# State-space stage: C spread by transfers into SBUF, ten of 32 read-outs on GpSimd, two projection banks, new queue orders

### Which function is being tuned?

```python
def _L1_attn_ref(x, w_in, conv_w, conv_b, w_xproj, w_dt, b_dt, A_log, D, w_out, ln_g, ln_b):
    ...                                   # layernorm; d_inner 512, d_state 16, d_conv 4
    xz = xn @ w_in
    x_b, z = jnp.split(xz, 2, axis=-1)
    ...                                   # causal convolution of x_b over 4 tokens
    x_b = _silu(jnp.transpose(xc, (0, 2, 1)))
    A = -jnp.exp(A_log)
    x_dbl = x_b @ w_xproj
    B_mat, C_mat = jnp.split(x_dbl, 2, axis=-1)
    dt = jax.nn.softplus(x_b @ w_dt + b_dt)

    def step(h, ins):
        dt_t, B_t, C_t, x_t = ins
        A_bar = jnp.exp(dt_t[:, :, None] * A[None])
        B_bar = dt_t[:, :, None] * B_t[:, None, :]
        h = A_bar * h + B_bar * x_t[:, :, None]
        y_t = jnp.einsum('bdn,bn->bd', h, C_t)
        return (h, y_t)
    ...
    y = jnp.transpose(y, (1, 0, 2)) + D * x_b
    y = y * _silu(z)
    return y @ w_out + residual
```

### What does the change do?

C is no longer made by TensorE. The whole result of the B/C projection (`xd`, 32x512) is stored, and both B and C are spread over the lanes by transfers, C into a new double buffer `c_bc` in SBUF; the bf16 split on GpSimd, `pick` and the bank `cb` go. Ten of the 32 read-outs of a pass (the set `by_pool`) are done by GpSimd right after a drive, the other 22 stay on VectorE. The freed PSUM bank becomes a second bank for the projections. The orders in which TensorE, ScalarE, VectorE and the transfer queue take the projections, sums and loads are new.

```diff
-        xd = sb("xd", [96, S], F32)
-        xd_res = out[0:96, 0:2, :].rearrange("p q d -> p (q d)")
+        xd = sb("xd", [2 * NS, S], F32)
...
-        b_bc = sb("b_bc", [P, 2, S], F32)
+        b_bc, c_bc = sb("b_bc", [P, 2, S], F32), sb("c_bc", [P, 2, S], F32)
...
-        ya, decay, cb, pp = pb("ya", [P, IC, S]), pb("decay", [P, 2, S]), pb("cb", [P, S]), pb("pp", [P, S])
+        ya, decay, pp = pb("ya", [P, IC, S]), pb("decay", [P, 2, S]), pb("pp", [P, 2, S])
...
+            by_pool = {(0, 1), (1, 0), (2, 0), (3, 0), (3, 1), (4, 0), (6, 0), (7, 1), (8, 0), (13, 0)}
...
+                    def load_c(p):
+                        source = cur if p < NP else other
+                        if core and p > 1:
+                            reads_to(sp, (2 * p - 4, 2 * p - 3))
+                        for k in range(2):
+                            sp.dma_start(c_bc[k * HS:k * HS + HS, p % 2, :], source["bc_d"][NS + 2 * (p % NP) + k].partition_broadcast(HS)
+                                         ).then_inc(c_loaded[p % 2], 16)
...
@@ gpsimd
-                    def split_b_c(i):
-                        high = other["bc"]
...
+                    def read_out(n, half):
+
+                        if n + 2 >= U and not prologue:
+                            pool.wait_ge(t["scan_done"], IC * (n + 1))
+                        if n > 1:
+                            pool.wait_ge(c_loaded[n // 2 % 2], c_needed(n // 2))
+                        blocks = slice(2 * half, 2 * half + 2)
+                        nc.gpsimd.tensor_tensor(state[:, n % NSLOT, blocks, :], state[:, n % NSLOT, blocks, :],
+                                                c_bc[:, n // 2 % 2, :].rearrange("p (a s) -> p a s", a=1).broadcast_to([P, 2, S]), ALU.mult).then_inc(t["pool_read"], 1)
...
+                        if core:
+                            for half in range(2):
+                                if (m - 2, half) in by_pool:
+                                    read_out(m - 2, half)
                         if prologue and m == 12:
                             add_soft(0)
                             add_soft(1)
+                        if prologue and m == 13:
                             weigh(0)
                             weigh(1)
...
@@ vector
                     def read_out(n, half):
                         blocks = slice(2 * half, 2 * half + 2)
                         dve.wait_ge(t["scan_done"], IC * n + 2 * half + 2)
-                        dve.wait_ge(t["c_done"], n // 2 + 1)
+                        if n > 1:
+                            dve.wait_ge(c_loaded[n // 2 % 2], c_needed(n // 2))
                         nc.vector.tensor_tensor(state[:, n % NSLOT, blocks, :], state[:, n % NSLOT, blocks, :],
-                                                cb[:, :].rearrange("p (a s) -> p a s", a=1).broadcast_to([P, 2, S]),
-                                                ALU.mult).then_inc(t["read_ready"], 1)
+                                                c_bc[:, n // 2 % 2, :].rearrange("p (a s) -> p a s", a=1).broadcast_to([P, 2, S]), ALU.mult).then_inc(t["read_ready"], 1)
...
-                        if core:
+                        if core and (n, half) not in by_pool:
                             read_out(n, half)
...
@@ tensor
-                    def spread_c(p):
-                        if p:
-                            pe.wait_ge(t["read_ready"], 4 * p)
-                        nc.tensor.matmul(cb[:, :], pick[:, p, :], cur["bc"][:, :], start=True, stop=True).then_inc(t["c_done"], 1)
-
                     def add_half(p, half, end_group=False):
                         if not end_group:
-                            pe.wait_ge(t["read_ready"], 4 * p + 3 + half)
+                            reads_to(pe, (2 * p, 2 * p + 1), (half,))
```

More of the change, by code:

```diff
@@ L758, in mamba_stage @@
                  "dt2": sb(f"dt2_{k}", [P, 2, IC, S], F32), "dtx2": sb(f"dtx2_{k}", [P, 2, IC, S], F32),
[L759 to L760 removed]
+                 "bc_d": bc_rows_d[k]} for k in range(2)]
+        b_bc, c_bc = sb("b_bc", [P, 2, S], F32), sb("c_bc", [P, 2, S], F32)
         drive = sb("drive", [P, 2, IC, S], F32)
         state = sb("state", [P, NSLOT, IC, S], F32)
[L764 removed]
+        ya, decay, pp = pb("ya", [P, IC, S]), pb("decay", [P, 2, S]), pb("pp", [P, 2, S])
         setup = semaphores(nc, ctx, ["m_loaded", "pool_filled", "dve_filled", "act_filled"])
         weights_loaded = ctx.enter_context(nc.semaphore("weights_loaded", num=FIRST_SEMAPHORE + 2 * SOFTWARE))
[L768 to L769 removed]
+        weight_loads = [(w_in[:, :, :], w["w_in"].rearrange("(c p) n -> p c n", p=P)), (fold2[:, :], w["fold2"]),
+                 (w_x[:, :, :], w["w_xproj"].rearrange("(c p) n -> p c n", p=P)),
                  (w_dt[:, :, :], w["w_dt"].rearrange("(c p) n -> p c n", p=P)),
@@ L826, in phase, with taken_by_dve, wait_taken, reads_to @@
             ahead, epilogue = ahead_row is not None, last_row is not None
[L827 to L830, removed]
+            uses = ["T0", "T1", "I0", "I1", "I2", "I3", "C0", "C1", "C2", "C3"] if prologue else []
+            uses += ["O0"] if epilogue else []
+            uses += ["D0", "D1", "D2", "D3"] if prologue else []
+            uses += ["O1"] if epilogue else []
+            uses += ["Z0", "Z1", "X", "Z2", "Z3"] if prologue else []
+            banks = [pp[:, 0, :], pp[:, 1, :]]
             turn = {name: i for i, name in enumerate(uses)}
+            by_pool = {(0, 1), (1, 0), (2, 0), (3, 0), (3, 1), (4, 0), (6, 0), (7, 1), (8, 0), (13, 0)}
             def bank(name):
                 return banks[turn[name] % len(banks)]
+            def taken_by_dve(name):
+                return name[0] == "O"
+            def wait_taken(engine, name):
+                mine = [u for u in uses[:turn[name] + 1] if taken_by_dve(u) == taken_by_dve(name)]
+                engine.wait_ge(t["dve_taken" if taken_by_dve(name) else "act_taken"], len(mine))
+            def reads_to(engine, units, halves=(0, 1)):
+                dve_order = [(n, h) for n in range(U) for h in range(2) if (n, h) not in by_pool]
+                pool_order = [(n, h) for n in range(U) for h in range(2) if (n, h) in by_pool]
+                for sem, done in ((t["read_ready"], dve_order), (t["pool_read"], pool_order)):
+                    count = max([done.index((n, h)) + 1 for n in units for h in halves if (n, h) in done], default=0)
+                    if count:
+                        engine.wait_ge(sem, count)
+            def c_needed(p):
+                return 16 * 2 * ((p + 1) // 2 if p % 2 else p // 2)
             def has_unit(m):
@@ L884, in _ @@
                     if core:
-                        for p in range(3, NP):
-                            load_b(p)
+                        load_b(2)
+                    if ahead:
+                        sp.dma_start(x_in[:, :, :], token_major(x_d[bass.ds(ahead_row * S, S), :])).then_inc(t["x_loaded"], 16)
+                    if core:
+                        load_b(3)
+                        load_c(2)
+                        load_c(3)
+                        load_b(4)
+                        load_c(4)
+                        load_b(5)
+                        load_c(5)
+                        load_b(6)
+                        load_b(7)
+                        load_c(6)
                     if prologue:
@@ L893, in _ @@
                         spread(other["dtx2"], soft, t["dtx_ready"], t["dtx_loaded"])
-                        sp.wait_ge(t["pp_taken"], turn["X"] + 1)
-                        sp.dma_start(other["b_d"], xd[0:NS, :]).then_inc(t["b_stored"], 16)
+                        wait_taken(sp, "X")
+                        sp.dma_start(other["bc_d"], xd[:, :]).then_inc(t["b_stored"], 16)
                         sp.wait_ge(t["b_stored"], 16)
+                    if core:
+                        load_c(7)
+                    if prologue:
                         load_b(NP)
+                        load_c(NP)
                         load_b(NP + 1)
@@ L902, in _ @@
                             sp.wait_ge(b_loaded[k], 32 * (NP // 2 if core else 1))
+                        sp.wait_ge(c_loaded[0], c_needed(NP) if core else 32)
                     if epilogue:
@@ L1033, in make_base @@
                         last.then_inc(t["base_ready"], 1)
-                    takes = {4: "T0", 5: "T1", 7: "I0", 11: "I1", 13: "I2", 15: "C0", 17: "C1", 21: "C2", 22: "I3", 25: "C3",
-                             29: "D0", 32: "D1", 35: "D2", 41: "D3", 49: "X", 57: "Z0", 60: "Z1", 63: "Z2", 64: "Z3"}
+                    takes = {4: ("T0", "T1",), 6: ("I0",), 11: ("I1",), 12: ("I2",), 17: ("I3",), 18: ("C0",), 22: ("C1",), 24:
+                             ("C2",), 25: ("C3",), 31: ("D0",), 35: ("D1",), 40: ("D2",), 41: ("D3",), 48: ("Z0",), 50: ("Z1",), 56:
+                             ("X",), 57: ("Z2",), 59: ("Z3",)}
                     if fold:
                         act.wait_ge(t["fold_done"], 1)
```

(60 more changed lines are left out.)

68 lines of the change are left out of this document (22 added, 46 removed).

### Where does the old version spend its time?

How to read it: one execution, slowest core, us unless ns; L and a number is a source line. 1 busy time by engine, 2 the same in 40 slices (tenths; PEclk the granted TensorE clock), 3 DMA queues, 4 the chain that set the end, 5 groups by cost and what they waited for, 6 DMA issues and landing times. The chain is left out here.

```text
span 3199.7 us, 33534 instructions
## 1 busy us (share of the span) xinstructions
PE 2481.5 (78%) x9976; PEld 1174.0 (37%) x9976; DVE 1906.8 (60%) x3089; ACT 1251.1 (39%) x2028; POOL 1385.3 (43%) x795
## 2 busy tenths in 40 slices
PE   5888888888548999966668777776877544999994
PEld 3333334333224555532223232222322122555552
DVE  3777677767342232220689888888988954223234
ACT  1354445545232222213455564645646322222220
POOL 2112222201224555531475665756667622455552
PEclk8898989989769999978789898899988766999997
DMA  4431233330154111122230312314033025311114
GB/s 89 57 47 37 37 43 47 54 47 8 35 207 148 45 44 43 44 83 59 64 93 30 106 48 75 79 46 107 23 81 76 26 73 214 116 44 45 45 44 174
DMA packets 139893, 222.39 MB, mean 70 GB/s; under 512 B 19941, under 2 KB 102757, under 8 KB 135621
## 3 DMA queue, kind: packets, MB, share of 16 engines
q1 hardware_dynamic: 111496, 170.19, 21.1%
q0 software_dynamic: 13632, 37.24, 3.8%
q10 hardware_dynamic: 14592, 12.85, 1.2%
HBM read 117.20 MB, written 44.04 MB: 50 GB/s over the span
## 5 line engine op out<-in xcount | busy, mean ns | idle before, releaser
L1076 DVE TENSOR_TENSOR_SCAN mamba_state<-mamba_decay,mamba_drive 128x512 f32<-128x512 f32 x512 | 597.1, 1208 | 188.5 <-PEq L63 90.9
L924 POOL TENSOR_TENSOR mamba_drive<-mamba_dtx,mamba_b_bc 128x2048 f32<-128x2048 f32 x128 | 579.4, 4531 | 257.2 <-DVE mamba_state L1076 235.2
L1742 PE MATMUL moe_h<-moe_w_all,moe_xs_t 128*128 x1136 | 538.0, 597 | 0.0
L1003 ACT ACTIVATE mamba_decay<-mamba_dt,mamba_a_neg 128x512 f32<-128x512 f32 x512 | 350.3, 689 | 385.2 <-DVE mamba_state L1076 384.8
L454 DVE TENSOR_REDUCE att_negmax<-att_ring 128x1 f32<-128x512 f32 x512 | 347.4, 688 | 162.8 <-PE att_ring L582 150.8
L402 ACT ACTIVATE att_probs<-att_st 128x512 f32<-128x512 f32 x512 | 288.4, 598 | 240.5 <-PE att_st L607 121.8
L1156 PE MATMUL mamba_ya<-mamba_state,mamba_fold 128*64 128x512 f32 x1024 | 289.1, 695 | 98.2 <-DVE mamba_state L1083 91.4
L1672 POOL TENSOR_TENSOR moe_hid<-moe_up,moe_sil 128x512 f32<-128x512 f32 x142 | 179.1, 1261 | 344.6 <-issue 315.5
L1083 DVE TENSOR_TENSOR mamba_state<-mamba_state,mamba_cb 128x1024 f32<-128x1024 f32 x256 | 305.1, 1197 | 2.6 <-PE mamba_cb L1149 2.6
L1759 PE MATMUL moe_opx<-moe_w_all,moe_hid_t 128*128 x1136 | 282.2, 391 | 2.2 <-ACT moe_hid_t L1692 2.2
L607 PE MATMUL att_st<-att_q,att_k 98*128 98x512 bf16 x512 | 208.2, 410 | 76.8 <-ACT att_probs L402 40.0
(11 more groups left out here) (251 smaller groups left out, 3221.8 us busy)
## 6 DMA issues: line engine op xcount, KB each, us to landing
moe_w_all<-in_w_all SPq DMA_DIRECT2D x16, 1536.0 KB, 18.6
mamba_dt<-mamba_padded SPq DMA_DIRECT2D x32, 512.0 KB, 7.0
mamba_dtx<-mamba_expert_rows SPq DMA_DIRECT2D x32, 512.0 KB, 8.6
mamba_b_bc<-b_rows SPq DMA_DIRECT2D x128, 128.0 KB, 2.9
att_q<-att_part SPq DMA_DIRECT2D x96, 128.0 KB, 4.6
att_k<-att_part SPq DMA_DIRECT2D x96, 128.0 KB, 5.2
moe_b_all<-in_b_all SPq DMA_DIRECT2D x16, 640.0 KB, 20.7
moe_x_rows<-x_rows SPq DMA_DIRECT2D x8, 1024.0 KB, 9.2
```

The lines of the kernel that those rows point to most:

```text
L924: nc.gpsimd.tensor_tensor(drive[:, m % 2, :, :], unit_of(source["dtx2"], m), over_blocks(b_bc[:, p % 2, :]), ALU.mult).then_inc(t["drive_r ...
L1003: nc.scalar.activation(decay[:, k % 2, :], source["dt2"][:, m % 2, i, :], ACT.Exp, scale=a_neg[:, m % 2, i, m // 2 % NP:m // 2 % NP + 1]). ...
L1076: nc.vector.tensor_tensor_scan(state[:, n % NSLOT, i, :], decay[:, k % 2, :], drive[:, n % 2, i, :], 0.0, ALU.mult, ALU.add).then_inc(t["s ...
L1742: last = nc.tensor.matmul(out[:, i % 2, :], xs_t[:, i % 2, c, :], w_all[:, bass.ds(e * WE + at + c * HID, HID)], start=(c == 0), stop=(c = ...
```

### What were the times without the change?

| what | value |
|---|---|
| median of 3 runs | 3207.11 us (3199.58 to 3209.55) |
| profiled execution, its own time | 3201.51 us |
| its span | 3199.7 us |
| mean granted TensorE clock | 0.889 of full speed |
| busy over the span: PE, DVE, ACT, POOL | 2481.5, 1906.8, 1251.1, 1385.3 us |
| scans, DVE | 512, 597.1 us, 1208 ns each |
| drives, POOL | 128, 579.4 us, 4531 ns each |
| read-outs, DVE | 256, 305.1 us, 1197 ns each |
| decays, ACT | 512, 350.3 us, 689 ns each |

### Did it help?

The edit cost 4.8% of the run time.

The changed kernel takes 3355.34 us (median of 4, 3349.05 to 3358.69) against 3205.27 us for the kernel before in the same comparison: ratio 1.0475, 95% interval 1.0453 to 1.0496. It is 150 us slower.

The account below looks back on a forecast made before the run. VectorE was taken to bound the state-space stage; with read-outs and GpSimd waiting for each other, a pass takes 137 us against 114, +184 us in eight, taken as +175: 3382 us, between 3290 and 3460.

Parts of the forecast that it names:

- The port: State-space stage: VectorE read-outs with two SBUF inputs and GpSimd operations wait for each other; port time 129 us a pass.
- The walk from unit to unit: State-space stage: units of 9.3 us (seven), 7.9 (eight), 8.9 (one); 137 us a pass against 114, +184 in eight.
- The first term: State-space units with both read-outs on VectorE: 9.3 us against 7.1; 35 us a pass, 282 in all, if every unit.
- the second: Ten read-outs on GpSimd take back 1.4 us in each of eight units, 0.4 in one; 93 us in all.
- the walk's own sum: State-space stage, eight passes: the unit-by-unit loss, 189 us, which the forecast wrote as 184 and took as 175.
- The sum: Whole kernel: +23 us a pass, +184 in eight, some won back in existing gaps, so +175 taken.
- GpSimd's own term: State-space stage: each read-out moved to GpSimd takes 2.18 us, 21.8 us a pass for ten.
- The strongest rival: State-space stage: read-outs and drives overlap freely, eight passes lose about 12 us each, 3111 us; chance of faster 0.06.

Follow-up runs that it names:

- both parts in the old orders: Kernel before with ten read-outs on GpSimd and VectorE's other 22 reading w_dt in SBUF as second input, multiplication by C left out in all 32: 3435.12 us, ratio 1.0741.

### Why was the prediction right?

The kernel became 150 us slower (3355.3 us against 3205.3), and the prediction of 3382 us, with a range of 3290 to 3460, had the direction and the cause. Two terms of its sum were mis-sized in opposite directions, so that its closeness is in part luck.

The main cause: VectorE's read-outs now take both inputs from SBUF, and an operation of that kind and a GpSimd operation run one after the other. The mean of the 176 read-outs on VectorE went from 1197 to 2441 ns, while the shortest stayed at 1190. The change of that operand alone (a weight tensor in SBUF in place of C in PSUM, with every order and all of GpSimd's work as before) took the kernel from 3198 to 3408 us, in one run. Putting a PSUM operand (a bank of constants) back into VectorE's read-outs of the changed kernel, with one projection bank in both, took it from 3426 to 3301 us, and the read-outs back to 1196 ns and the drives from 5063 to 4520.

**The port.** The forecast rested on one attention operation that had taken 2551 ns where 682 is normal, and that had ended 0.55 us after the GpSimd operation inside which it began; the forecast called that one normal duration. That reading held for the read-outs of this stage, which end 1.08 us after GpSimd's operation where 1.19 is a whole one. The Trainium skill, page "SBUF — State Buffer", section "Who interferes with whom", states it as a rule: "A DVE instruction with two SBUF inputs contends with a GpSimd instruction that reads SBUF". By that rule the traces agree, in both directions: a read-out behind a drive took 3.29 us in place of 1.19, a drive behind a read-out 5.34 in place of 4.53, and scans with one input in PSUM stayed at 1.20 beside either.

**The walk from unit to unit.** The forecast followed one unit (four scans and two read-outs) through both engines. It put a unit with both read-outs on VectorE at 9.3 us against 7.1. With the operand alone changed the trace shows 8.81 against 6.72 in units where nothing else happens. Both figures were too high, since back-to-back scans start 1.12 us apart and their recorded 1.20 us overlap, but the difference, 2.1 against 2.2 us, held. What this walk found, and a sum of work per engine does not, is that the engines alternate: GpSimd stood idle for 3.47 us in such a unit, although VectorE had just waited for it.

Over whole passes the walk did less well. If every read-out were on VectorE it would cost 16 x 2.2 = 35 us a pass, 282 us in all; the changed kernel with no read-out on GpSimd lost 175 us (3380 against 3205), and the kernel before with the operand alone changed lost 210. The ten read-outs on GpSimd were to take 93 us of that back (1.4 us in each of eight units, 0.4 in one), and they took back 25. The first term was 107 us too high and the second 68, and what is left is the 39 us between the walk's own sum, 189 us (the forecast wrote 184 and then took 175), and the 150 that came. The walk took units in which nothing else happens, but in a pass other work of VectorE and GpSimd stands between them: there a part of the wait falls into gaps that were there before, and a part of what a read-out on GpSimd saves is lost again.

**The sum.** The forecast took 175 us and 150 came. By VectorE's busy time in the stage, the moved read-outs gave back 80 x 1.192 = 95 us, and those left grew by 176 x 1.242 = 219 us (428.4 us busy in place of 305.1 in all), which leaves 123 us. The forecast did not have the next term: other VectorE operations with two SBUF inputs that used to fall into GpSimd's gaps now meet it. The weighting of the expert rows went from 21.1 to 70.5 us in the stage, and two operations on four elements a lane from 7.3 to 26.9. VectorE's idle time, on the other side, fell from 124 to 91 us. Together that is 159 of the 161 us by which the stage grew.

**GpSimd's own term.** It was taken as 2.18 us for a read-out, from an operation of the same size; undisturbed ones took 2.37 us. That is 2 us a pass, 15 us in eight passes if all of it counts.

**The other side of the bet.** The strongest rival was that the engines overlap freely and 12 us a pass are gained, for 3111 us. This was wrong in a second way that the prediction did not see. With the ten read-outs moved in the old orders, and VectorE's operand left in PSUM, read-outs and drives kept their undisturbed 1199 and 4526 ns and the kernel still took 3308 us against 3198. VectorE's waits for decays grew from 35 to 166 us: TensorE's queue stood behind late read-outs of GpSimd, the projections behind TensorE's sum, the decays behind the projections, and VectorE idled up to 13 us at a time. The weighting of the expert rows was held as well, for 39 us in all. How the 110 us divide between the two was not measured. Busy time taken off the limiting engine was not time gained.

**The rest of the change.** With both parts in the old orders the kernel took 3435 us, and the changed one 3355: the new orders with the second bank take back 80 us. The second bank is worth 71 us of it (3426 us without it), so the new orders and the transfers of C by themselves give 9 us, which is near the 7 us by which the kernel before differs between comparisons. The ten read-outs on GpSimd are worth 25 us (3380 us without them). The lower granted clock, 0.82 against 0.89 of full speed in the stage, came with a TensorE busy 64% of it in place of 73%; no run held the clock fixed, so its share is open. A version with the new orders, two banks and C in PSUM was not tried, as the second bank is the one in which C stood. If the operand's 125 us could be taken from 3355 as they stand, it would be near 3230 us, an estimate that still is no gain over 3205.

### What carries over to other kernels?

Before an operand of VectorE moves from PSUM to SBUF, look at whether the operation then reads SBUF twice and whether GpSimd works beside it: here it was the place of one operand, not the amount of work, that cost 125 to 210 us. Look for the wait in the durations (minimum, median and maximum of one group), since here it did not show as idle time. And follow one unit through all engines in order before counting on work moved to an engine with spare time: in queues that keep their order its lateness reaches engines that it never touches.

### What did the runs show of the hardware?

Small VectorE operations are held as well, also one with a single SBUF tensor. In the changed kernel, within the stage (busy us, mean ns):

```profile
L1161 DVE TENSOR_TENSOR mamba_scale_n<-mamba_ln_rstd 128x4 f32<-128x4 f32 x6 | 13.9, 2314 | 0.0
L1159 DVE TENSOR_SCALAR mamba_scale_r<-mamba_ln_rstd 128x4 f32<-128x4 f32 x6 | 13.0, 2159 | 0.0
```

Both work on four elements a lane. The first took 150 ns in the kernel before; the second, one tensor and a constant, took 1066 ns in the stage there, as it already met the end of a drive, and 170 ns in the two instances ahead of the stage. One instance of it in the kernel before (start us, duration us), which ends 0.03 us after the drive:

```profile
2278.61 4.53 POOL L924 TENSOR_TENSOR mamba_drive<-mamba_dtx,mamba_b_bc 128x2048 f32<-128x2048 f32 x1
...
2282.11 1.06 DVE L1113 TENSOR_SCALAR mamba_scale_r<-mamba_ln_rstd 128x4 f32<-128x4 f32 x1
```

In the changed kernel the order of issue decides who waits: the read-out issued 0.22 us ahead of a drive ran in 1.19 us, and the one issued 0.07 us behind a GpSimd operation took 3.36.
